# Hypergraph layer on 8 cores: waits of TensorE left out, first bias spread later, output norms of samples 1 and 2 by root, all lists reordered

## The diff under test

- The steps of TensorE take a flag `waited`, with which they leave out waits for tiles that an earlier step of the same engine has already waited for. Waits for W1 and the second layer's weights are made for sample 0 only.
- `spread_b1` (the bias of layer 1, put on all partitions by two matmuls) stands behind the sums of sample 0 and the first gather instead of ahead of it, and the remainder of b1 is cut by VectorE instead of GpSimd.
- W1's rounding moves from ScalarE to VectorE, and the rounding of A of sample 0 from VectorE to ScalarE.
- 1/sqrt(var + eps) of the output norm of samples 0 and 1 was an add and a power on GpSimd; now ScalarE takes the root and VectorE inverts it, as for sample 2 before. (Samples count from 0 here, as in the code.)
- All lists are ordered anew; no step of the computation is added or left out.

```diff
@@ -29,6 +29,7 @@
     Y_SCALED_AT_CUT = {3}
     EDGES_APART = (0,)
     LAST_SUMMED = {1}
+    OUT_ROOTS = {0, 1, 2}
     TURNED_BY_SP = (4, 4, 2, 2)
     assert C == B * P and D == B * P and (N, B) == (4, 2) and HB == QB
 
...
         @block.gpsimd
-            def cut_b1():
-                pool.wait_ge(b1hi_made, 1)
-                pool.tensor_tensor(b1_lo[:], b1_row[:], read(b1_hi[:]), ALU.subtract).then_inc(b1lo_made, 1)
-
...
-            def out_var(n):
-                for b in range(B):
-                    pool.wait_ge(mvo_made[b], n + 1)
-                pool.tensor_tensor(var_o[:, n], mv_o[:, n, :, 1], out_eps[:], ALU.add).then_inc(varo_made, 1)
-
             def out_shift(n):
                 pool.wait_ge(rstdo_made, n + 1)
                 pool.wait_ge(minus_mean_made, n + 1)
                 pool.tensor_tensor(shift_o[:, n], minus_mean_o[:, n], rstd_o[:, n], ALU.mult).then_inc(shift_made, 1)
-
-            def out_rstd(n):
-                pool.wait_ge(varo_made, n + 1)
-                pool.tensor_tensor(rstd_o[:, n], var_o[:, n], minus_half[:], ALU.pow).then_inc(rstdo_made, 1)
...
@@ -434,23 +420,19 @@
             hidden_var(1)
             cut_y(0, 1)
             hidden_rstd(1)
+            cut_t(2, 1)
+            hidden_var(2)
             cut_t(2, 0)
-            hidden_var(2)
-            cut_t(2, 1)
             hidden_rstd(2)
+            cut_y(1, 0)
             cut_y(1, 1)
-            out_var(0)
-            cut_y(1, 0)
-            out_rstd(0)
+            hidden_var(3)
+            cut_t(3, 1)
+            out_shift(0)
+            hidden_rstd(3)
             cut_t(3, 0)
-            out_shift(0)
-            cut_t(3, 1)
-            hidden_var(3)
-            out_var(1)
-            hidden_rstd(3)
-            out_rstd(1)
+            add_beta(3)
             out_shift(1)
-            add_beta(3)
             out_shift(2)
 
...
         @block.scalar
-
-            def cut_w1(b):
-                act.wait_ge(w1_loaded[b], 16)
-                act.activation(w1t_hi[:, b], w1t_in[:, b], ACT.Copy).then_inc(w1hi_made[b], 1)
...
@@ -628,95 +606,97 @@
             act.wait_ge(consts_made, 1)
             act.activation(warm[:], ones[:, 0:1], ACT.Sqrt)
             cut_row0(0)
+            cut_factor(0, 0)
+            cut_factor(0, 1)
+            scale_edges(0, 0)
             cut_b1()
-            cut_factor(0, 1)
-            cut_factor(0, 0)
-            scale_edges_lo(0, 1)
             cut_x(0)
+            cut_s(0, 1)
             cut_s(0, 0)
             cut_row0(1)
-            cut_s(0, 1)
-            keep_b1()
             cut_factor(1)
             scale_edges(1, 1)
             scale_edges_lo(1, 1)
-            cut_w1(0)
-            cut_w1(1)
-            cut_s(1, 0)
+            scale_edges_lo(1, 0)
+            cut_a(0)
             cut_x(1)
             cut_s(1, 1)
+            cut_s(1, 0)
+            keep_b1()
             cut_row0(2)
-            cut_x(2)
             cut_factor(2)
             scale_edges(2, 0)
+            cut_x(2)
             scale_edges_lo(2, 1)
             scale_edges_lo(2, 0)
             halve_affine()
+            relu(0, 0)
+            weigh_gain(3)
+            cut_a(1)
+            cut_s(2, 0)
+            halve_b2()
+            cut_s(2, 1)
+            weigh_gain(1)
             weigh_gain(2)
-            weigh_gain(1)
-            cut_s(2, 1)
-            cut_s(2, 0)
...
+            hidden_squares(0)
             cut_a(3)
             hidden_squares(1)
             relu(2, 0)
             relu(2, 1)
             cut_t(1, 0)
+            cut_t(1, 1)
             hidden_mean(2)
-            cut_t(1, 1)
             turn(2)
             cut_y(0, 0)
+            cut_y(0, 1)
             hidden_squares(2)
-            cut_y(0, 1)
+            relu(3, 0)
             relu(3, 1)
+            cut_t(2, 1)
             cut_t(2, 0)
-            relu(3, 0)
-            cut_t(2, 1)
             turn(3)
             cut_y(1, 0)
             cut_y(1, 1)
+            cut_t(3, 1)
             cut_y(2, 1)
+            out_minus_mean(0)
+            out_root(0)
             cut_t(3, 0)
-            cut_t(3, 1)
-            out_minus_mean(0)
             cut_y(2, 0)
+            weigh_beta_row(3, 0)
+            normalise_out(0, 1)
+            scaled_cut_y(3, 1)
             normalise_out(0, 0)
             weigh_beta_row(3, 1)
-            normalise_out(0, 1)
-            weigh_beta_row(3, 0)
+            out_root(1)
+            scaled_cut_y(3, 0)
             out_minus_mean(1)
-            scaled_cut_y(3, 1)
-            scaled_cut_y(3, 0)
             normalise_out(1, 0)
-            out_minus_mean(2)
-            out_root(2)
             normalise_out(1, 1)
             last_mean(1)
+            out_root(2)
+            out_minus_mean(2)
             last_squares(1)
             last_root(1)
             last_root(0)
...
         @block.vector
         def _(dve):
+            def cut_b1():
+                dve.wait_ge(b1hi_made, 1)
+                dve.tensor_tensor(b1_lo[:], b1_row[:], read(b1_hi[:]), ALU.subtract).then_inc(b1lo_made, 1)
+
...
 
-            def round_a(n):
-                dve.wait_ge(a_done, B * (n + 1))
-                if n >= RING:
-                    for b in range(B):
-                        dve.wait_ge(z_done[b], n - RING + 1)
-                dve.tensor_copy(a_hi[:, n % RING], a_ps[:, n % RING]).then_inc(ahi_made[n], 1)
+            def round_w1(b):
+                dve.wait_ge(w1_loaded[b], 16)
+                dve.tensor_scalar(w1t_hi[:, b], w1t_in[:, b], 1.0, 0.0, ALU.mult, ALU.add,
+                                  accum_out=spare_w1[:, b:b + 1]).then_inc(w1hi_made[b], 1)
 
             def beta_scales(n):
 
@@ -765,8 +747,9 @@
                                          in1=read(y_hi[:, n, b]), op0=ALU.mult, op1=ALU.subtract).then_inc(ylo_made[n][b], 1)
 
             def invert_root(n):
-                dve.wait_ge(std_made, 1)
-                dve.wait_ge(rstdo_made, n)
+                dve.wait_ge(std_made, len([m for m in OUT_ROOTS if m <= n]))
+                if n and n - 1 not in OUT_ROOTS:
+                    dve.wait_ge(rstdo_made, n)
                 dve.reciprocal(rstd_o[:, n], std_before[:, n]).then_inc(rstdo_made, 1)
 
...
@@ -903,111 +886,114 @@
             make_h(0, 1)
             invert_counts(0, 0)
             invert_counts(0, 1)
-            scale_edges(0, 0)
             scale_edges(0, 1)
             scale_edges_lo(0, 0)
+            scale_edges_lo(0, 1)
+            cut_b1()
+            cut_s(0, 1)
             cut_s(0, 0)
             make_h(1, 1)
             make_h(1, 0)
             clamp_degrees(0)
             invert_counts(1)
-            cut_s(0, 1)
             invert_degrees(0)
+            scale_edges(1, 0)
             node_scale(0)
-            scale_edges(1, 0)
-            scale_edges_lo(1, 0)
-            round_a(0)
+            round_w1(0)
+            round_w1(1)
             cut_a(0)
-            cut_s(1, 0)
+            make_h(2, 1)
             make_h(2, 0)
-            make_h(2, 1)
             clamp_degrees(1)
             invert_counts(2)
+            cut_s(1, 1)
+            cut_s(1, 0)
             invert_degrees(1)
-            cut_s(1, 1)
             scale_edges(2, 1)
             node_scale(1)
             scale_z(0, 0)
             scale_z(0, 1)
             weigh_beta(0)
             make_h(3, 0)
+            weigh_beta(1)
+            make_h(3, 1)
+            cut_a(1)
+            cut_s(2, 0)
+            clamp_degrees(2)
+            invert_counts(3)
+            invert_degrees(2)
             cut_s(2, 1)
-            cut_s(2, 0)
-            make_h(3, 1)
-            clamp_degrees(2)
-            weigh_beta(1)
-            invert_degrees(2)
-            invert_counts(3)
-            cut_a(1)
             weigh_beta(2)
...
+            beta_scales(3)
             cut_g(0)
-            node_scale(3)
             hidden_stats(0, 0)
-            beta_scales(3)
             scale_z(2, 0)
+            hidden_moments(0, 0)
             scale_z(2, 1)
-            hidden_moments(0, 0)
             cut_g(1)
             turn_blocks(2, 0)
             turn_blocks(2, 1)
             cut_a(3)
             scale_y(0, 0)
+            scale_y(0, 1)
             hidden_stats(1, 0)
+            scale_z(3, 0)
             hidden_moments(1, 0)
-            scale_y(0, 1)
             scale_z(3, 1)
             hidden_stats(2, 0)
-            scale_z(3, 0)
+            turn_blocks(3, 0)
+            turn_blocks(3, 1)
             hidden_moments(2, 0)
-            turn_blocks(3, 1)
-            turn_blocks(3, 0)
             scale_y(1, 1)
             scale_y(1, 0)
+            hidden_stats(3, 0)
             add_up(0, 1)
+            hidden_moments(3, 0)
             add_up(0, 0)
...
         @block.tensor
                 product(o_ps[:], [(ones_cut[:], b1_hi[:]), (ones_cut[:], b1_lo[:])]).then_inc(b1_spread, 1)
 
-            def sums(n, b, rows, small, waits, edges, first, last):
```

(262 more changed lines are left out.)

154 lines of the change are left out of this document (69 added, 85 removed).

## The computation

```python
H  = (adj != 0)                       # edges
Dn = 1 / (H @ adj[0])                 # per node; 0 where the sum isn't positive
Be = 1 / H.sum(axis=0)                # per edge
conv(x, W, b) = Dn * (H @ (Be * (H.T @ (x @ W.T)))) + b

h = layer_norm(relu(conv(x, W1, b1))) * gamma + beta   # eps 1e-5
y = conv(h, W2, b2) + x
out = (z - mean(z)) / sqrt(var(z) + 1e-5)  with z = x + y
```

## Where the time went without the edit

| | us |
|---|---|
| median of 2 runs (57.98 to 58.48) | 58.23 |
| the profiled execution's own time | 57.89 |
| its span on the slowest core (all cores: 54.1 to 55.0) | 55.0 |
| PE busy, of the span | 46.6 (86%) |
| DVE busy | 42.5 (78%) |
| ACT busy | 38.6 (71%) |
| POOL busy | 37.8 (69%) |

### One profiled run, no edit

One profiled execution on the slowest core, in us unless ns is written; L12 is line 12 of the kernel. 1 busy time (PEld: TensorE's weight loads), 2 busy tenths in 40 slices (PEclk: granted clock), 3 DMA queues, 4 the chain that ended last, 5 costly groups with the idle time before them and its releaser, 6 DMA issues.

```text
span 54.5 us, 1185 instructions; the slowest of 8 cores (54.1 to 55.0 us)
## 1 busy us (share of the span) xinstructions
PE 46.6 (86%) x306; PEld 42.7 (78%) x306; DVE 42.5 (78%) x133; ACT 38.6 (71%) x102; POOL 37.8 (69%) x62
## 2 busy tenths in 40 slices
PE   2999999999999999999999999992999899990000
PEld 2999979988999878888998989972998899770000
DVE  3009589799899999999999999519979979658700
ACT  0557879996999998999999376091527594688800
POOL 6002992697957999996995999459998999901000
PEclk9999999999999999999999999999999999999995
DMA  0199998999300004943950086000690003104082
GB/s 0 68 367 128 203 315 294 373 273 315 71 18 0 0 6 71 206 107 56 201 128 0 1 202 186 8 0 0 130 261 0 0 0 125 68 0 177 15 306 78
DMA packets 4903, 6.49 MB, mean 119 GB/s; under 512 B 545, under 2 KB 3233, under 8 KB 4898
## 3 DMA queue, kind: packets, MB, share of 16 engines
q1 hardware_dynamic: 4032, 5.64, 38.6%
q10 hardware_dynamic: 866, 0.79, 4.3%
HBM read 3.28 MB, written 1.05 MB: 79 GB/s over the span
## 4 chain that ended last, share of the span: by engine, by line
PE 59%; DMA 14%; ACT 11%; issue 5%; ACTq 2%; DVE 2%; POOL 0%; DVEq 0%; POOLq 0%
PE z_ps L1025 16%; DMA turned<-blocks_turned 14%; PE s_ps L1025 14%; PE a_ps L1025 11%; PE a_ps L1031 10%; PE o_ps L1025 3%; PE y_ps L1025 3%; ACT t_hi L605 3%; ACTq L529 2%; ACT hid L586 2%; ACT skip L618 2%; DVE blocks_turned L816 1%; ACT hid L583 1%; ACT spare_squares L554 1%; PE y_ps L1115 1%
## 5 line engine op out<-in xcount | busy, mean ns | idle before, releaser
L374 POOL TENSOR_TENSOR t_lo<-turned,t_hi 128x512 fp32r<-128x512 f32 x8 | 10.2, 1287 | 2.7 <-ACT t_hi L605 2.7
L1031 PE MATMUL a_ps<-ones 128*128 128x128 f32 x28 | 6.0, 384 | 1.0 <-POOL HTb_lo L398 1.0
L816 DVE STREAM_TRANSPOSE blocks_turned<-hid 128x512 f32<-128x512 f32 x8 | 5.3, 692 | 1.7 <-ACT hid L586 1.7
L1031 PEld LDWEIGHTS a_ps<-ones 128*128 128x128 f32 x28 | 5.6, 290 | 1.1 <-POOL HTb_lo L398 1.0
L605 ACT ACTIVATE t_hi<-turned 128x512 fp32r<-128x512 f32 x8 | 4.9, 624 | 2.1 <-DMA turned<-blocks_turned 2.1
L808 DVE SCALAR_TENSOR_TENSOR pre<-z_ps,dn,b_all 128x512 f32<-128x512 f32 x8 | 5.8, 744 | 0.3 <-PE z_ps L1025 0.3
L341 POOL TENSOR_TENSOR skip<-x_in,b_half 128x512 f32<-128x512 f32 x4 | 5.1, 1299 | 0.0
L324 POOL TENSOR_TENSOR x_lo<-x_in,x_hi 128x512 fp32r<-128x512 f32 x4 | 5.1, 1296 | 0.0
L731 DVE TENSOR_SCALAR_CACHE_REDUCE HT<-adj_in 128x256 fp32r<-128x256 f32 x8 | 3.1, 412 | 2.6 <-DMA adj_in<-adj_t 2.6
L1025 PE MATMUL z_ps<-w1t_hi,a_hi 128*128 128x512 f32 x16 | 4.9, 399 | 0.0
L1025 PE MATMUL z_ps<-w1t_hi,a_lo 128*128 128x512 f32 x16 | 4.5, 395 | 0.0
(11 more groups left out here) (140 smaller groups left out, 158.2 us busy)
## 6 DMA issues: line engine op xcount, KB each, us to landing
turned<-blocks_turned SPq DMA_DIRECT2D x12, 128.0 KB, 2.7
x_in<-x SPq DMA_DIRECT2D x4, 256.0 KB, 6.7
adj_in<-adj_t SPq DMA_DIRECT2D x3, 256.0 KB, 7.1
out<-skip SPq DMA_DIRECT2D x3, 256.0 KB, 2.1
w_affine<-w2t_gamma_beta SPq DMA_DIRECT2D x1, 516.0 KB, 8.7
w1t_in<-w1t SPq DMA_DIRECT2D x2, 256.0 KB, 5.9
turned<-blocks_turned ACTq DMA_DIRECT2D x4, 128.0 KB, 3.2
adj_in<-adj_t SPq DMA_DIRECT2D x1, 128.0 KB, 3.2
```

The lines of the kernel that those rows point to most:

```text
L374: pool.tensor_tensor(by_quarter(t_lo[:, n % RING, b]), by_feature(n, b), by_quarter(read(t_hi[:, n % RING, b])), ALU.subtract).then_inc(tl ...
L816: dve.transpose(in_blocks(n, b), hid[:, n % RING, b]).then_inc(blocks_made[b], 1)
L1031: pe.matmul(a_ps[:, RING - 1, 0, 0:P], ones[:], ones[:], start=True, stop=True)
```

## On the chip

The edit saved 4.6% of the run time.

| | before | after |
|---|---|---|
| median, us | 58.24 (10 runs) | 55.52 (12 runs) |
| ratio, 95% interval | | 0.9537 (0.950 to 0.957) |
| profiled execution: time, longest span, us | 57.89, 55.0 | 55.65, 53.5 |
| time less longest span, us | 2.89 | 2.15 |
| median core: first product with W1 (`z_ps`) starts, us | 10.95 | 10.65 |

The last four rows are read from TensorE's timeline on all eight cores. They split the gain of 2.7 us: 0.2 to 0.3 in the first half, 1.6 in the second, nothing at the end, and 0.7 to 0.8 that no span shows. The third of them is steady: 22.0 to 22.2 us on every core before, 20.4 to 20.6 after.

The account below looks back on a forecast made before the run. The prediction took TensorE to bound the kernel, so only closing its holes pays. It summed 58.23 - 1.2 + 0.2 + 0.3 + 0.1 = 57.6, with a little for the second wait 57.5 us, range 56.5 to 58.5.

Parts of the forecast that it names:

- the covered waits themselves are worth nearly nothing: On TensorE: leaving out waits already made gains nearly nothing, as matmuls follow each other without holes; no term in the sum.
- the landing of sample 2's transfer at 36.10 us: Second half: ScalarE's `cut_t(2, 0)` waits for a transposing transfer until 36.10, with `relu(3, 0)` queued behind it.
- 0.5 us lost in the head: Head: 0.2 us lost at the first product with w1, and perhaps 0.3 us waiting for `cut_a(1)`.
- The relu of sample 3 ahead of the cuts of sample 2: Second half: block transpose about 1.5 us earlier, TensorE's 1.19 us wait gone, transfers 0.7 us or more sooner; gain 1.2 us.
- this replacement: Second half: GpSimd's cuts of `t_lo`, 1.3 us each, become what TensorE waits for, for some tenths.
- 0.2 us lost to W1's rounding: Head: rounding moved to VectorE behind sample 1's edges ends at about 11.6, past the first product's 11.40; 0.2 us lost.
- 0.3 to the rounding of A of sample 1: Head: sample 1's hidden product directly follows sample 2's sums, so TensorE may wait 0.3 us for `cut_a(1)`.
- The end, forecast as 0.1 us lost: End: sample 2's root, 0.28 us, moves between last mean and last squares; about 0.1 us lost after the gathers' return.

## Looking back

### Why the time fell more than predicted

The prediction was a gain of 0.7 us, to 57.5 us, from 56.5 to 58.5; the kernel took 55.52 us, 2.7 us less than before, below the range.

**The main cause** of the 2.7 us is the new lists together with the other edits around them: with these alone, and every wait of TensorE kept, the kernel took 56.13 us, 2.1 us less than before. From the first product of the projection to the last matmul it took 21.2 us instead of 22.1, it began this stretch 0.1 to 0.3 us sooner, and the time outside the span was 2.2 us instead of about 3.0. The other 0.6 us came with the waits left out, and not because waits cost time: the stretch went on to 20.5 us since a load of TensorE's own program no longer fell into a data transfer.

**The load.** In the kernel before, a block of 16 KB of TensorE's instructions is loaded at 32.9 us, in the middle of the transfer that transposes sample 2's hidden tile. The slowest DMA of that transfer takes 4.4 to 4.7 us instead of 3.3 to 3.5, and ScalarE, VectorE, GpSimd and then TensorE wait for it in turn. With the covered waits left out (waits for tiles that an earlier step of TensorE has already waited for), the program is some 60 instructions shorter and the load comes at the end of the transfer or behind it. Three kernels show that it is the load. With the waits alone left out and no list changed, the stretch fell from 22.1 to 20.9 us and the kernel took 55.98 us against 58.30, about half of this gain being time outside the span. With all waits kept and 48 instructions added ahead, so that the load came at 28.3 us, before the transfer, the stretch was 20.9 us too and the kernel took 56.18 us. With waits left out only behind the load, the stretch stayed at 22.1. So in the old lists the load costs 1.2 us of the stretch. In the new lists, where both relus of sample 3 stand ahead of the wait for the transfer, it costs 0.6.

**The step that failed first: "the covered waits themselves are worth nearly nothing: matmuls already follow each other without holes."** The observation is right: from the first product with W1 to the first of the projection TensorE took 15.73 us with the covered waits and without them, and 15.79 us with 48 more. The conclusion is wrong: leaving them out was worth 0.6 us in the new lists and 2.3 us in the old ones. A wait is also an instruction, and the page shows the instruction queues beside the others. The prediction took the landing of sample 2's transfer at 36.10 us as given, and the length of the program moved it.

**Two more terms were off by as much.** The sum had 0.5 us lost in the head, where 0.2 to 0.3 were gained, and no term for the time outside the span, where 0.7 to 0.8 were gained. With the 0.6 of the waits these make up the distance to the forecast.

**The relu of sample 3 ahead of the cuts of sample 2, forecast as 1.2 us.** The chain was read rightly: relu, block transpose, `scale_y`, TensorE. Moving that relu alone in the kernel before took away TensorE's wait of 1.0 to 1.2 us and put 0.6 us for GpSimd's cut in its place; the stretch fell by 0.55 us, and the time by no amount that the executions can tell from nothing (ratio 0.996, 0.990 to 1.002). The prediction had named this replacement, at some tenths. The changed kernel with its waits put back is the nearest to what was forecast, since the transfer is as late there as before: its stretch is 0.9 us shorter. With the transfer landing early, putting one relu back costs 0.9 us of the kernel's time. The second half gained 1.6 us in all; that this lies near 1.2 is in part luck, since 0.6 of it is the load.

**The head, forecast as 0.2 us lost to W1's rounding and 0.3 to the rounding of A of sample 1.** Neither came. The rounding of W1 ended at 10.5 us on the slowest core, not 11.6, since VectorE was done with sample 1's edges sooner than assumed. The first product with W1 ran at 10.65 us on the median core, 0.3 us sooner than before. The rounding of A left no wait of TensorE of 0.2 us or more. One that nobody forecast came instead, on three cores: 0.2 to 0.5 us for `g_hi`, which ScalarE makes behind the landing of sample 0's transfer. On those cores the first block of TensorE's program is loaded during that transfer (at 20.4 to 21.0 us, not 18.9 to 19.3), so it may be the same cause once more; no run took it apart.

**The end, forecast as 0.1 us lost.** From the last matmul's start to the end of the span it took 5.8 us both times: a tenth is about what can be read here.

**Outside the span**, nothing was forecast; 0.7 to 0.8 us went there. The time less the longest span was 2.4 to 3.4 us in the kernel before and 2.1 to 2.2 in the changed one. In the old lists it fell to 1.8 or 1.9 with all covered waits left out, with 14 wait instructions fewer late in TensorE's program and with 48 instructions more in it. In the new lists it stayed at 2.2 when the waits were put back. So in the old lists it hangs on how long TensorE's program is, and not on the waits as such. The third block may be why. With 724, 729 and 786 instructions it is loaded at 45 to 48 us, inside the span, and with 668 and 677 no trace has it. In the two kernels with 738 it comes behind the last instruction; the trace of the kernel before has it on three cores, at 56.4 to 56.9 us, 2.2 to 2.3 us after their spans ended. Core 1, whose span is 54.1 us, in the window from 54 to 58 us:

```profile
DMA packets 1, 0.02 MB, mean 4 GB/s; under 512 B 0, under 2 KB 0, under 8 KB 0
q8 instruction: 1, 0.02, 1.4%
```

That the program's end waits for this load would fit, and isn't shown. Why the new lists keep 2.2 us where the old ones reach 1.8 is open too.

**What each part is worth.** New lists and the other edits alone 2.1 us (56.13), waits left out alone 2.3 (55.98), both 2.7. Of the lists only the relu was taken apart; the head, the later bias and the roots were not tried alone.

### What to carry to other kernels

When a DMA is slower than its like (here 4.6 us against 2.7 for the median), look at which packets were served in that stretch, the instruction queues among them, before any list is blamed or moved. A program's length ahead of a tight transfer is then a thing to tune: instructions left out or added shifted the block load here by 1 to 4.6 us. Look at all cores after such a shift, and at the other loads, as they can fall into another transfer. The proof that it is the load, and not the work left out, is to add instructions and see the kernel get faster. And an edit on one line can read as worthless alone while the next wait behind it hides most of it: here the moved relu took 0.55 us off one stretch of the old kernel and nothing measurable off its time, and was worth 0.9 us in the new one.

### What the runs showed of the hardware

- A block of TensorE's program is one DMA packet of 16 KB. In all kernels here the second one comes 13 to 18 us after the first, when TensorE has got 180 to 275 instructions further. In the kernel before the second packet took about 1 us (on core 4 it stands as 60.4% of 16 engines' time in a window of 0.1 us, which is 0.97 us of one engine), and the transfer around it landed 1.2 us late. The Trainium skill ("DMA: Bandwidth & Descriptors", section "Queues, rings and completion order") says that a DMA engine takes turns between its queues packet by packet and finishes a whole packet before switching; a 16 KB packet ahead of data packets of under 2 KB behaves as if so here: the transfer's last packets come one by one, 1.2 us behind the rest. It did so when the load came 1.8 to 2.3 us after the transfer's last issue, and not at 2.5 us or more.
- Satisfied waits on TensorE cost next to nothing where matmuls are queued: 48 more among matmuls of 512 columns lengthened the stretch they stand in from 15.73 to 15.79 us, and 14 fewer in the second half left that stretch at 22.1 us.
- Time outside the span can differ by 1.1 us between kernels of the same work (2.9 and 1.8 us in the profiled executions before and with the waits left out). A comparison of spans alone would have missed a quarter of this change.
